# VectorE's order at the batch boundary: the last state mixing behind the next batch's first messages

### Which function is being tuned?

```python
h = relu(layernorm(x))
# convolutions along the nodes, both with batch norm
c = relu(bn1(conv1(h)));  x_conv = relu(bn2(conv2_17taps(c)) + h)
# messages
s = h @ w_se.T + b_se                      # 3 numbers per node
A = exp(-dist(s, s)) * adj
msg = relu(h @ w_msg.T + b_msg)
x_nmp = A @ msg
# gated mixing of the state
gi = concat(x_conv, x_nmp) @ w_ih.T + b_ih;  gh = h @ w_hh.T + b_hh
r = sigmoid(gi_r + gh_r);  z = sigmoid(gi_z + gh_z);  n = tanh(gi_n + r * gh_n)
x = x + (1 - z) * n + z * h
```

### What was edited?

The mixing becomes a helper, `mix_state`. A body still mixes chunk m = 0 at its end. The two mixings of m = 1 move into the next body: half 0 ahead of its messages, then messages 0 to 3, then half 1, then the three splits of conv1 with messages 4 to 6 between them. Behind the last body the two mixings stand on their own. The other engines' instructions are the same.

```diff
+            def mix_state(b, p, m, h):
+
+                i = 4 * b + 2 * m + h
+                cut = slice(h * HALF, (h + 1) * HALF)
+                dve.wait_ge(pool_d, i + 1)
+                nc.vector.tensor_tensor(res[:, m, cut], res[:, m, cut], h_lo[:, p, m, cut], ALU.add).then_inc(g_dlo, 1)
+                dve.wait_ge(g_dlo, i + 1)
+                dve.wait_ge(act_z, i + 1)
+                nc.vector.scalar_tensor_tensor(res[:, m, cut], tz[:, h], 1.0, res[:, m, cut], ALU.add, ALU.mult).then_inc(g_mix, 1)
+                dve.wait_ge(g_mix, i + 1)
+                nc.vector.scalar_tensor_tensor(res[:, m, cut], res[:, m, cut], 0.5, cand[:, h],
+                                               ALU.mult, ALU.add).then_inc(g_res, 1)
...
+                if not first(b):
+                    mix_state(b - 1, 1 - p, 1, 0)
+                for t in range(4):
+                    message(t)
+                if not first(b):
+                    mix_state(b - 1, 1 - p, 1, 1)
                 wait(dve, pe_c2, 2 * 9 * b)
                 if first(b):
                     dve.wait_ge(pads, 6)
-                for i in range(3):
-                    split_conv1(i // 2, i % 2)
-                    message(2 * i)
-                    message(2 * i + 1)
-                message(T - 2)
+                split_conv1(0, 0)
+                message(4)
+                split_conv1(0, 1)
+                message(5)
+                split_conv1(1, 0)
+                message(6)
 
                 if not first(b):
                     add_rows(b - 1, (0,))
...
-                    for h in range(H):
-                        i = 4 * b + 2 * m + h
-                        cut = slice(h * HALF, (h + 1) * HALF)
-
-                        dve.wait_ge(pool_d, i + 1)
-                        nc.vector.tensor_tensor(res[:, m, cut], res[:, m, cut], h_lo[:, p, m, cut], ALU.add).then_inc(g_dlo, 1)
-                        dve.wait_ge(g_dlo, i + 1)
-                        dve.wait_ge(act_z, i + 1)
-                        nc.vector.scalar_tensor_tensor(res[:, m, cut], tz[:, h], 1.0, res[:, m, cut], ALU.add, ALU.mult).then_inc(g_mix, 1)
-                        dve.wait_ge(g_mix, i + 1)
-                        nc.vector.scalar_tensor_tensor(res[:, m, cut], res[:, m, cut], 0.5, cand[:, h],
-                                                       ALU.mult, ALU.add).then_inc(g_res, 1)
+                    if m == 0:
+                        mix_state(b, p, 0, 0)
+                        mix_state(b, p, 0, 1)
...
             batches(dve, body)
+            mix_state(B - 1, (B - 1) % 2, 1, 0)
+            mix_state(B - 1, (B - 1) % 2, 1, 1)
             add_rows(B - 1, range(4))
```

### Where does the old version spend its time?

How to read it: one execution, slowest core, us unless ns; L and a number is a source line. 1 busy time by engine, 2 the same in 40 slices (tenths; PEclk the granted TensorE clock), 3 DMA queues, 4 the chain that set the end, 5 groups by cost and what they waited for, 6 DMA issues and landing times.

```text
span 2395.5 us, 41551 instructions
## 1 busy us (share of the span) xinstructions
PE 2304.4 (96%) x15188; PEld 1505.2 (63%) x15188; DVE 1422.3 (59%) x3077; ACT 874.8 (37%) x1538; POOL 537.1 (22%) x481
## 2 busy tenths in 40 slices
PE   6599999999999999999999999999999999999998
PEld 5475665747566485765747566574756647576673
DVE  6874664638467374745637465563846637474653
ACT  4342433324243332433334243332424333243431
POOL 1031221303122131311303122130312213131220
PEclk9799999999999999999999999999999999999998
DMA  5220211202121030211202021120211103021110
GB/s 194 88 61 27 67 58 45 71 11 88 36 63 62 11 98 18 85 40 46 71 18 93 23 73 53 44 72 18 85 33 63 62 11 98 18 85 40 38 51 27
DMA packets 68824, 134.53 MB, mean 56 GB/s; under 512 B 8438, under 2 KB 12150, under 8 KB 68598
## 3 DMA queue, kind: packets, MB, share of 16 engines
q1 hardware_dynamic: 65958, 128.96, 16.9%
q10 hardware_dynamic: 2640, 2.62, 0.3%
HBM read 114.32 MB, written 17.24 MB: 55 GB/s over the span
## 4 chain that ended last, share of the span: by engine, by line
issue 66%; POOL 18%; PE 11%; DVE 3%; ACT 1%; DMA 1%; POOLq 0%; SPq 0%; DVEq 0%; ACTq 0%
POOL a_lo L821 11%; PE ps L1413 4%; PE ps L1268 4%; POOL m_lo L817 3%; POOL a_hi L828 3%; PE ps L1361 2%; POOL rstd L811 1%; PE ps L508 0%; DVE w_lo L374 0%; PE ps L522 0%; PE ps L1346 0%; POOLq L820 0%; DMA w_raw<-in_weights 0%; DVE w_raw L388 0%; PE ps L557 0%
## 5 line engine op out<-in xcount | busy, mean ns | idle before, releaser
L1413 PE MATMUL ps<-seq_hi,w_hi 128*128 128x256 f16 (+1 forms) x2560 | 699.2, 273 | 0.2
L1413 PE MATMUL ps<-seq_hi,w_lo 128*128 128x256 f16 (+1 forms) x2560 | 698.3, 273 | 0.0
L1413 PE MATMUL ps<-seq_lo,w_hi 128*128 128x256 f16 (+1 forms) x2560 | 698.1, 273 | 0.0
L821 POOL TENSOR_TENSOR a_lo<-E,a_hi 128x512 f16<-128x512 f32 x256 | 310.4, 1215 | 697.6 <-ACT a_hi L886 697.4
L879 ACT ACTIVATE E<-ps,nsq 128x512 f32<-128x512 f32 x256 | 176.1, 688 | 484.3 <-PE ps L1346 348.6
L1094 DVE SCALAR_TENSOR_TENSOR E<-E,adj 128x512 f32<-128x512 f32 x256 | 203.6, 805 | 226.2 <-ACT E L879 226.0
L1413 PEld LDWEIGHTS ps<-seq_lo,w_hi 128*128 128x128 f16 x2560 | 250.2, 98 | 71.6
L828 POOL TENSOR_TENSOR a_hi<-h_hi,a_lo 128x512 f32<-128x512 f16 x64 | 85.7, 1339 | 930.9 <-ACT a_lo L947 930.9
L1413 PEld LDWEIGHTS ps<-seq_hi,w_hi 128*128 128x128 f16 x2560 | 249.4, 97 | 47.3 <-issue 2.1
L1413 PEld LDWEIGHTS ps<-seq_hi,w_lo 128*128 128x128 f16 x2560 | 249.1, 97 | 32.3
L1233 DVE SCALAR_TENSOR_TENSOR a_lo<-ps,a_lo 128x512 f32<-128x512 f32 x64 | 44.3, 692 | 372.5 <-PE ps L1268 369.2
(11 more groups left out here) (189 smaller groups left out, 3729.4 us busy)
## 6 DMA issues: line engine op xcount, KB each, us to landing
adj<-in_adj_t SPq DMA_DIRECT2D x256, 256.0 KB, 2.7
xrow<-in_x SPq DMA_DIRECT2D x16, 512.0 KB
tr<-in_x SPq DMA_DIRECT2D x32, 256.0 KB, 2.7
out<-c2f SPq DMA_DIRECT2D x32, 256.0 KB, 2.1
out<-tr SPq DMA_DIRECT2D x32, 256.0 KB, 2.4
xrow<-in_x SPq DMA_DIRECT2D x16, 484.0 KB
c2f<-in_x SPq DMA_DIRECT2D x32, 242.0 KB
w_raw<-in_weights SPq DMA_DIRECT2D x8, 512.0 KB, 4.8
```

The source lines that it names most:

```text
L821: nc.gpsimd.tensor_tensor(a_lo[:, j % T], E[:, j % 2], a_hi[:, j % T], ALU.subtract).then_inc(pool_alo, 1)
L1413: ins = nc.tensor.matmul(ps[:, bank, at:at + width], w[:, col:col + P], v[:, k, s, a:a + width], start=(k == 0 and a == 0 and i == 0), sto ...
```

### What were the times without the change?

| what | before |
|---|---|
| median time of 3 runs | 2398.19 us (2397.75 to 2401.05) |
| span of the profiled execution | 2395.5 us |
| mean granted TensorE clock | 0.984 |
| TensorE matmul busy | 2304.4 us (96%) |
| VectorE busy | 1422.3 us (59%) |
| ScalarE busy | 874.8 us (37%) |
| GpSimd busy | 537.1 us (22%) |

### Faster or slower?

Change in run time: +1.4%.

The changed kernel takes 2431.14 us (median; 2425.69 to 2439.34) against 2398.15 us: a ratio of 1.0137, 95% interval 1.0117 to 1.0158. It is slower by 33 us, where 12 us were forecast. The profiled execution has a span of 2423.9 us, 28.4 us above that of before; the mean granted clock is nearly the same (0.983 against 0.984).

The account below looks back on a forecast made before the run. The prediction took TensorE, busy 96% of the span, to bound the kernel. Nine boundaries losing 1.3 us each (12 us) and six jumps about even gave 2398 + 12 = 2410 us; it predicted 2409, 8 in 10 between 2392 and 2422.

Parts of the forecast that it names:

- The gate: At the batch boundary: the fifth message tile starts at once, and convolution 2 waits instead for VectorE's first row addition.
- The term for the order: At nine no-jump boundaries: mixing, splits and messages queue behind the fourth message, delaying the first row addition; 0.9 us each.
- the term for GpSimd: At nine no-jump boundaries: a mixing operation moved next to GpSimd's message work may be held; 0.4 us added.
- About even: At six jumps: messages gain about 2.5 us, but TensorE stops about 3.5 us before convolution 2, where the clock falls.

### Why the prediction had the direction right and the size wrong

The measured outcome has one main cause: the change moved the second mixing (and all three splits of conv1's low parts) on VectorE into the time in which GpSimd computes the low parts of the messages, and beside that work five VectorE operations took 5.32 us instead of 3.45 at a boundary inside the loop. TensorE waited for what came behind them. With GpSimd's message operation cut from 256 to 8 columns the changed order took 2395.97 us, the kernel before with the same cut 2395.36 us; with the full operation they took 2431 and 2398 us. Of the 2.74 us that a boundary inside the loop lost, GpSimd's work makes about 1.7 and the new order alone 1.08.

- **The gate was right.** The prediction said that the fifth message tile would no longer wait and that convolution 2 would wait for VectorE's first row addition instead. It did, 2.72 us long inside the loop, with the addition named as the releaser. With the first two additions put three operations earlier convolution 2 started 1.9 us earlier, and the kernel took 2408.17 us.
- **The term for the order was right.** Forecast was 0.9 us a boundary from the order alone, since the fourth message can't be evicted before its tile is there and all the mixing and splitting stands behind it. The two kernels with the cut GpSimd operation differ by 1.08 us at a boundary inside the loop; 2.74 less the 1.87 us by which the five operations took longer gives 0.87.
- **The step that failed is the term for GpSimd, put at 0.4 us and measured at about 1.7 to 1.9 us.** The prediction let one mixing operation be held, and no split. It did not follow the two engines through the stretch: an operation that began while the other engine's ran took 0.3 to 0.5 us longer, and so was still running when the other engine began its next. Two mixing operations and the first split were held in such a chain, by 0.35 to 0.5 us each, and the third split met GpSimd once more, for 0.5 us; the second lost 0.07. That makes 2.74 us instead of 1.3 at a boundary that is no jump, 25 us for nine of them instead of 12. The Trainium skill states the rule in "SBUF — State Buffer", section "Who interferes with whom": a VectorE instruction with two inputs in the SBUF contends with a GpSimd instruction that reads the SBUF, and the order of issue decides which of the two is held. The trace agrees: the mixing operation that began 0.05 us after GpSimd's took 1.17 us, while in the kernel before a split that began 0.10 us ahead of GpSimd's operation kept 0.68 us; the message evictions, with one input in the PSUM and one in the SBUF, stayed at 0.41 to 0.43 us.
- **"About even" at the six boundaries where the loop jumps back came out, in part by luck**: 144.31 us from batch to batch before and 144.29 after. The forecast was that the stop moves from the messages to convolution 2 and that the clock then falls there. It did: the stop of 3.0 to 3.4 us with which the messages lost the clock is gone, a stop of 2.6 to 3.1 us before convolution 2 took its place, and there convolution 2 began at 1.2 GHz. (That the clock before stayed at 0.50 for all the remaining messages, as the forecast had it, holds at two of the six; at the other four it was low for 2.7 to 3.4 of their 4.0 to 4.3 us.) But the order alone, to which the prediction put a stop of 3.5 us, does not make it: with GpSimd's message operation cut to 8 columns the stop was 2.3 to 2.75 us, the clock stayed at 1.00 at five of the six, and a jump won 1.75 us. GpSimd's full work took that gain away, and the prediction had not counted it there. How much of it is holding and how much VectorE's wait of 1.04 us for a message buffer that GpSimd had not yet read (0.47 us with the cut), no run separates.
- **The clock at the other boundaries was not foreseen.** At the nine boundaries that are no jump, a stop of 2.65 to 2.72 us before convolution 2 left the granted clock at 1.00 at seven; at one of the other two a batch that otherwise takes 142.77 us took 144.43. The timed runs spread from 2425.69 to 2439.34 us, with mean clocks from 0.983 to 0.978. By an estimate from these numbers, a mean clock lower by 0.005 over 2430 us is 12 us of TensorE's time; between the two runs at the ends lie 13.6 us. That more boundaries lost the clock in the longer runs, and that this is what stands between the 28 us of the profiled run and the 33 us of the median, is argued from these numbers and not shown, as only the shortest of them has a trace.

That the mixing's place is the harmful part, and not the splits', was shown with both mixings put back ahead of the messages: 2393.38 us, ratio 0.9986 (0.9977 to 0.9996), although a split there was still held and took 1.16 us. That mixing then lies in the time in which VectorE would have waited for the message tiles, and is over before GpSimd begins its message work.

### What carries over to other kernels?

Before an operation is moved on one engine's queue, look at what the other engines do in the stretch where it lands: here VectorE's operations with two SBUF inputs met GpSimd's, and being second cost up to 0.5 us each, one after the other. Fill a queue's wait with work that is ready and undisturbed there, and follow the stop that is removed to the next thing that TensorE needs from the same queue; with the second mixing in that wait the change lost nothing, behind the fourth message it lost 33 us.

### What did the runs show of the hardware that was not expected?

The length of a stop alone did not tell whether the clock fell. In the changed kernel, stops of 2.56 to 3.13 us behind the jump were followed by a convolution at a clock of 0.50 at all six places, while stops of 2.65 to 2.72 us at the other boundaries left it at 1.00 at seven of nine. With GpSimd's message operation cut to 8 columns, stops of 2.3 to 2.5 us behind the jump left it at 1.00 five times, and one of 2.75 us was followed by a clock of 0.50. With both mixings ahead of the messages, two stops of 1.4 to 2.0 and of 1.7 to 1.8 us, with the messages and rows between them, left it at 1.00 at all six. What decides between stops of nearly the same length stays open.

The jump back also costs VectorE time for which the profile shows no wait. In the kernel after, its timeline there reads:

```profile
544.42 0.69 DVE L1253 SCALAR_TENSOR_TENSOR a_lo<-ps,a_lo 128x512 f32<-128x512 f32 x1
548.49 0.69 DVE L996 TENSOR_TENSOR a_hi<-a_hi,h_lo 128x512 f32<-128x512 f32 x1 [3.38 <-issue]
```

It idled for 3.38 us without a wait that the profile shows, against 0.64 us (for GpSimd) at a boundary inside the loop. The Trainium skill says in "Runtime: NRT & Kernel Launch", section "Instruction fetch mechanics", that a taken branch breaks the sequential prefetch of instructions, and that the engine has to wait for a fetch when the target lies outside the window of instructions at hand; that this is the reason here no run shows.
